# Gate and up projections by Strassen's seven products, in a transformer layer on eight cores

## The diff under test

Gate and up are computed for two blocks of 128 hidden features (a pair) and two halves of 512 tokens at a time. Each of the two weights is taken as a 2 x 2 matrix of blocks A (features out x features in), the tokens as a 2 x 2 matrix X, and the four results come from Strassen's seven products, each of eight matmuls of 128 x 512, so 14 products for a pair. The sums of tokens (`XS1` to `XS7`) are made once; the sums and differences of weight blocks are made on VectorE from the uint8 weights, in a ring of nine slots; two single blocks are cast on ScalarE. Two of the three kinds of PSUM bank are read between products and accumulated further. VectorE makes the results from banks and copies; ScalarE takes silu of gate and scales up; GpSimd multiplies them. Down weights come in chunks of 512 columns, and the down products go chunk by chunk. In the last round GpSimd scales `ACC`, a DMA adds the residual, and the final layer norm has a buffer for each tile, with its scaling split among GpSimd, ScalarE and VectorE.

```diff
+STEPS = ("M4g", "M4u", "M2g", "M2u", "M5g", "M5u", "M3g", "M3u", "M1g", "M1u", "M7g", "M7u", "M6g", "M6u")
+NSLOT = 9
+BANK_A = {"g": 2, "u": 3}
+BANK_B = {"g": 4, "u": 5}
+BANK_E = {"g": 0, "u": 1}
+DOWN_BANKS = (6, 7, 0, 1, 2, 3, 4, 5)
+def down_groups(r):
+    if r < NROUND - 1:
+        return [(t, oc) for oc in range(4) for t in range(NQT)]
+    return [(t, oc) for oc in range(4) for t in range(4)] + [(t, oc) for t in range(4, NQT) for oc in range(4)]
...
         @block.gpsimd
...
+            def hidden(pr, name, half, th, up, gate):
+                e.wait_ge(us_ok, gated(pr, name))
+                e.wait_ge(silu_ok, gated(pr, name))
+                k = (2 * pr + half) % 8
+                e.tensor_tensor(HB[:, k * 1024 + th * 512: k * 1024 + th * 512 + 512],
+                                up, gate, OP.mult).then_inc(h_ok, 1)
+            def residual(t):
+                e.wait_ge(zm_ok, 4 * t + 4)
+                e.dma_start(ACC[:, t * 2048:(t + 1) * 2048], xn_d.ap()[t],
+                            accum_op=OP.add).then_inc(xr_dma[t], 16)
...
         @block.scalar
...
             for pr in range(NPAIR):
...
+                copy_bank(pr, "S4g", "M4g", G0, bank("A", "g"))
+                copy_bank(pr, "S4u", "M4u", U0, bank("A", "u"))
+                if k == 1:
+                    down_cast(4 * r)
+                elif k == 2:
+                    down_cast(4 * r + 1)
+                e.wait_ge(cmb_ok, combo(pr, "Vg"))
+                silu(pr, "C21", G1, 1)
+                silu(pr, "C12", G2, 0)
+                if pr + 1 < NPAIR:
+                    raw_block(pr + 1, "M4g", "g", "A22")
...
+                if k == 3:
+                    down_cast(4 * r + 2)
+                    down_cast(4 * r + 3)
...
         @block.vector
...
+            def operands(c0, c1):
+                e.tensor_tensor(tokens(XS6, c0, c1), tokens(XS3, c0, c1), tokens(XS2, c0, c1),
+                                OP.subtract).then_inc(xop_ok, 1)
+                e.tensor_tensor(tokens(XS1, c0, c1), tokens(XS2, c0, c1), tokens(XS5, c0, c1),
+                                OP.add).then_inc(xop_ok, 1)
+                e.tensor_tensor(tokens(XS7, c0, c1), tokens(XS7, c0, c1), tokens(XS5, c0, c1),
+                                OP.subtract).then_inc(xop_ok, 1)
+                e.tensor_tensor(tokens(XS3, c0, c1), tokens(XS3, c0, c1), tokens(XS5, c0, c1),
+                                OP.add).then_inc(xop_ok, 1)
+            def total(pr, step, w, a, b):
+                n = block_no(pr, step)
...
+                e.scalar_tensor_tensor(slot[n % NSLOT], raw(w, a), -256.0, raw(w, b),
+                                       OP.add, OP.add).then_inc(blk_v, 1)
+            def differ(pr, step, w, a, b):
...
+                e.tensor_tensor(slot[n % NSLOT], raw(w, a), raw(w, b), OP.subtract).then_inc(blk_v, 1)
...
+            def pair(pr):
...
+                total(pr, "M1u", "u", "A11", "A22")
+                differ(pr, "M7g", "g", "A12", "A22")
+                e.wait_ge(cp_ok, copied(pr, "S4g"))
+                e.wait_ge(st_mm, product_done(pr, "M2g"))
+                minus(pr, "C21g", G1, G0, bank("B", "g"))
+                differ(pr, "M7u", "u", "A12", "A22")
...
+                minus(pr, "C21u", U1, U0, bank("B", "u"))
+                differ(pr, "M6g", "g", "A21", "A11")
+                differ(pr, "M6u", "u", "A21", "A11")
+                e.wait_ge(st_mm, product_done(pr, "M3g"))
+                plus(pr, "Vg", G2, bank("B", "g"), G1)
+                minus(pr, "C12g", G2, G2, bank("A", "g"))
...
+            done = 0
+            for n, (t, oc) in enumerate(down_groups(NROUND - 1)):
+                y = YB[t][:, oc * 512:(oc + 1) * 512]
+                e.wait_ge(dn_mm, 32 * (NROUND - 1) + n + 1)
+                e.tensor_tensor(y, ps[DOWN_BANKS[n % 8]][:], wide[:, oc * 512:(oc + 1) * 512],
+                                OP.mult).then_inc(ym_ok, 1)
...
+                if n >= 16 and done < NQT - 1 and n % 2 == 1 and (done < 4 or n >= 4 * done + 7):
+                    y_scale(done)
+                    done += 1
...
         @block.tensor
...
+            def product(pr, step, out, first):
+                n = block_no(pr, step)
+                x = XOP[step[:2]]
+                for dc in range(8):
+                    r = e.matmul(out, slot[n % NSLOT][:, dc * 128:(dc + 1) * 128],
+                                 x[:, dc * 512:(dc + 1) * 512],
+                                 start=(first and dc == 0), stop=(dc == 7), skip_group_check=not first)
+                    if dc == 7:
+                        r.then_inc(st_mm, 1)
+            def pair(pr):
+                fresh = pr % 4 == 0 and pr > 0
+                for w in "gu":
+                    e.wait_ge(blk_a, act_block(pr, "M4" + w))
+                    if pr:
+                        e.wait_ge(cmb_ok, combo(pr - 1, "C11" + w))
+                    if fresh:
+                        e.wait_ge(acc_ok, 8 * pr)
+                    elif pr == 0:
+                        e.wait_ge(rs_ok, 4 * NQT)
+                        e.wait_ge(xs4_ok, 4)
+                    product(pr, "M4" + w, bank("A", w), True)
...
+                for w in "gu":
+                    e.wait_ge(blk_a, act_block(pr, "M3" + w))
+                    e.wait_ge(cmb_ok, combo(pr, "C21" + w))
+                    if pr == 0:
+                        e.wait_ge(xop_ok, 8)
+                    product(pr, "M3" + w, bank("B", w), False)
...
-            for ic in range(NIC):
...
-                proj_gu(ic, w, s4, [0, 1], g_mm)
-                e.wait_ge(u_cast, ic + 1)
-                if k >= 2:
-                    e.wait_ge(h_ok, 2 * (ic - 1))
-                proj_gu(ic, w + 1, s4 + 2, [0, 1], u_mm)
```

More of the change, by code:

```diff
@@ L156, in build_nc @@
         ystd_ok = ent(nc.semaphore("ystd_ok"))
[L157 removed]
+        yn_a = ent(nc.semaphore("yn_a"))
+        yn_p = ent(nc.semaphore("yn_p"))
+        yn_v = ent(nc.semaphore("yn_v"))
         set_ok = ent(nc.semaphore("set_ok"))
@@ L205, in build_nc, with raw, bank @@
         HB = reg(AWa, 16384, 8192, BF16)
-        wbf = [wst[:, i * 2048:(i + 1) * 2048] for i in range(4)]
-        WK = wbf[0]
-        WQ = wbf[1]
+        G0, G1, G2, G3, U0, U1, U2, YJ = [reg(AWa, 2048 * i, 512, F32) for i in range(8)]
+        slot = [wst[:, i * 1024:(i + 1) * 1024] for i in range(NSLOT)]
+        WK = wst[:, 0:2048]
+        WQ = wst[:, 2048:4096]
         WV = wst[:, 4096:8192]
+        def raw(w, which):
+            i = {"A11": 0, "A12": 1, "A21": 2, "A22": 3}[which]
+            return STG[w][:, i * 1024:(i + 1) * 1024]
+        def bank(kind, w):
+            return ps[{"A": BANK_A, "B": BANK_B, "E": BANK_E}[kind][w]][:]
         @block.sync
@@ L242, in _ @@
             load_wd(0)
-            load_wd(1)
-            for ic in range(NIC):
[L245 to L251, removed]
+            for pr in range(NPAIR):
+                r = pr // 4
+                if pr + 1 < NPAIR:
+                    load_g(pr + 1)
+                    load_u(pr + 1)
+                if pr % 4 == 1:
+                    load_wd(4 * r + 1)
+                elif pr % 4 == 2:
+                    load_wd(4 * r + 2)
+                elif pr % 4 == 3:
+                    load_wd(4 * r + 3)
+                    if r + 1 < NROUND:
+                        load_wd(4 * r + 4)
+            for t in range(NQT - 1):
+                if t < 4:
+                    e.wait_ge(yn_p, t + 1)
+                else:
+                    e.wait_ge(yn_a, t - 3)
+                e.dma_start(y_d.ap()[t], YB[t]).then_inc(y_dma, 16)
+            e.wait_ge(yn_v, 1)
+            e.dma_start(y_d.ap()[NQT - 1, :, 0:1024], YB[NQT - 1][:, 0:1024]).then_inc(y_dma, 16)
+            e.wait_ge(yn_a, 4)
+            e.dma_start(y_d.ap()[NQT - 1, :, 1024:2048], YB[NQT - 1][:, 1024:2048]).then_inc(y_dma, 16)
+            e.wait_ge(y_dma, 16 * (NQT + 1))
         @block.gpsimd
@@ L322, in _ @@
+            for t in range(4):
+                y = YB[t]
+                e.wait_ge(ynmr_ok, t + 1)
+                e.tensor_scalar(y, y, yrstd[:, t:t + 1], ynmr[:, t:t + 1], OP.mult, OP.add).then_inc(yn_p, 1)
         @block.scalar
@@ L405, in _, with raw_block, down_cast @@
-            gate_cast(0)
-            gate_cast(1)
+            def raw_block(pr, step, w, which):
+                n = block_no(pr, step)
+                e.wait_ge(g_dma if w == "g" else u_dma, 16 * (pr + 1))
+                if n >= NSLOT:
+                    e.wait_ge(st_mm, n - NSLOT + 1)
+                elif n == 0:
+                    e.wait_ge(pj_mm, PROJ_GROUPS)
+                e.activation(slot[n % NSLOT], raw(w, which), AF.Identity, bias=c128[:]).then_inc(blk_a, 1)
+            def down_cast(ch):
+                r = ch // 4
+                oc = ch % 4
+                e.wait_ge(wd_dma, 16 * (ch + 1))
+                if r == NROUND - 1 and oc >= 2:
+                    dst = WDX[oc - 2]
```

(211 more changed lines are left out.)

408 lines of the change are left out of this document (200 added, 208 removed).

## The computation

```python
x = layernorm(x + attention(x, w_qkv, b_qkv, w_out, b_out))      # x: 4 x 2048 x 2048 float32

def ffn(h, gate_w, gate_scale, up_w, up_scale, down_w, down_scale):
    Wg = (gate_w.astype(float32) - 128.0) * gate_scale[:, None]  # 8192 x 2048
    Wu = (up_w.astype(float32) - 128.0) * up_scale[:, None]      # 8192 x 2048
    Wd = (down_w.astype(float32) - 128.0) * down_scale[:, None]  # 2048 x 8192
    return (silu(h @ Wg.T) * (h @ Wu.T)) @ Wd.T

x = layernorm(x + ffn(x, ...))
```

## Where the time went without the edit

| | us |
|---|---|
| time of the kernel, median of 3 | 2335.8 |
| the three runs | 2334.57, 2779.78, 2335.8 |
| span of the profiled execution, slowest core | 2333.2 |
| spans of the eight cores | 2320.4 to 2333.2 |
| TensorE busy (matmul) | 2217.3 (95%) |
| VectorE busy | 870.7 (37%) |
| ScalarE busy | 685.5 (29%) |
| GpSimd busy | 89.2 (4%) |
| granted TensorE clock, mean of the slowest core | 0.980 |

### One profiled run, no edit

How to read it: one execution, slowest core, us unless ns; L and a number is a source line. 1 busy time by engine, 2 the same in 40 slices (tenths; PEclk the granted TensorE clock), 3 DMA queues, 4 the chain that set the end, 5 groups by cost and what they waited for, 6 DMA issues and landing times.

```text
span 2333.2 us, 33575 instructions; the slowest of 8 cores (2320.4 to 2333.2 us)
## 1 busy us (share of the span) xinstructions
PE 2217.3 (95%) x13024; PEld 1180.9 (51%) x13024; DVE 870.7 (37%) x1851; ACT 685.5 (29%) x790; POOL 89.2 (4%) x101
## 2 busy tenths in 40 slices
PE   3899999999999779999999999999999999999993
PEld 1567766776677434444444444444444444444441
DVE  0155555555555645323213213123123122134454
ACT  0243434343434321331230320420511411312323
POOL 2000000000000123100000000000000000000000
PEclk9999999999999889999999999999999999999997
DMA  9613122222131564320120110110200200201312
GB/s 170 90 19 55 19 38 37 38 37 38 19 55 20 84 152 154 135 73 19 37 63 10 55 55 1 58 52 1 82 28 7 79 24 19 73 19 55 110 53 108
DMA packets 40586, 130.47 MB, mean 56 GB/s; under 512 B 4208, under 2 KB 12400, under 8 KB 35056
## 3 DMA queue, kind: packets, MB, share of 16 engines
q0 software_dynamic: 19984, 68.16, 13.9%
q1 hardware_dynamic: 20448, 60.16, 8.1%
HBM read 153.48 MB, written 16.78 MB: 73 GB/s over the span
## 4 chain that ended last, share of the span: by engine, by line
PE 92%; DMA 2%; DVE 2%; issue 1%; ACT 1%; another core or an unknown queue 0%; POOL 0%; DVEq 0%; ACTq 0%; POOLq 0%
PE ps L784 38%; PE ps L843 15%; PE ps L631 10%; PE ps L657 9%; PE ps L772 5%; PE ps L645 5%; PE ps L699 3%; PE ps L674 3%; PE ps L741 3%; PE ps L829 2%; DMA AXa<-xkv 2%; DVE AZa L595 1%; ACT wst L433 1%; DVE AZa L600 0%; DMA wst<-wqk 0%
## 5 line engine op out<-in xcount | busy, mean ns | idle before, releaser
L784 PE MATMUL ps<-AZa,wst 128*128 128x512 bf16 x4096 | 885.5, 379 | 3.0 <-DVE AZa L514 3.0
L784 PEld LDWEIGHTS ps<-AZa,wst 128*128 128x128 bf16 x4096 | 400.6, 98 | 486.1 <-issue 3.3
L843 PE MATMUL ps<-AZa,AWa 128*128 128x512 bf16 x1792 | 391.8, 381 | 6.6 <-DVE AZa L595 6.6
L421 ACT ACTIVATE gsb<-ps,gsc_s 128x512 f32<-128x512 f32 x128 | 81.0, 683 | 933.2 <-PE ps L784 933.2
L562 DVE SCALAR_TENSOR_TENSOR AWa<-ps,usc_s,gsb 128x512 bf16<-128x512 f32 x128 | 90.2, 747 | 699.8 <-PE ps L784 699.8
L843 PEld LDWEIGHTS ps<-AZa,AWa 128*128 128x128 bf16 x1792 | 175.8, 98 | 221.3 <-issue 12.7
L631 PE MATMUL ps<-AXa,wst 128*128 128x512 bf16 x1024 | 239.0, 388 | 44.9 <-DMA AXa<-xkv 39.5
L657 PE MATMUL ps<-wst,AXa 128*128 128x256 bf16 x2048 | 233.4, 273 | 0.0
L657 PEld LDWEIGHTS ps<-wst,AXa 128*128 128x128 bf16 x2048 | 200.3, 98 | 29.8 <-issue 0.3
L587 DVE TENSOR_TENSOR AXa<-ps,AXa 128x512 f32<-128x512 f32 x192 | 130.5, 690 | 189.5 <-PE ps L843 167.2
L631 PEld LDWEIGHTS ps<-AXa,wst 128*128 128x128 bf16 x1024 | 101.7, 100 | 167.7 <-issue 55.5
(11 more groups left out here) (65 smaller groups left out, 1182.0 us busy)
## 6 DMA issues: line engine op xcount, KB each, us to landing
stg<-wgu SPq DMA_DIRECT2D x64, 512.0 KB, 3.6
wst<-wqk POOLq DMA_DIRECT2D x32, 512.0 KB, 6.2
stg<-wd SPq DMA_DIRECT2D x64, 256.0 KB, 2.6
AXa<-xkv POOLq DMA_DIRECT2D x16, 512.0 KB, 46.7
wst<-wv POOLq DMA_DIRECT2D x8, 1024.0 KB, 8.3
AXa<-wout POOLq DMA_DIRECT2D x8, 1024.0 KB, 31.4
AWa<-xq SPq DMA_DIRECT2D x8, 1024.0 KB, 6.0
xn<-AWa POOLq DMA_DIRECT2D x8, 1024.0 KB, 4.2
```

What stands on the lines that cost most here:

```text
L784: r = e.matmul(ps[bank + th][:], wbf[w][:, dc * 128:(dc + 1) * 128], XNT[:, dc * 1024 + th * 512: dc * 1024 + th * 512 + 512], start=(dc = ...
L843: r = e.matmul(ps[bank][:], HB[:, kk * 1024 + t * 128: kk * 1024 + t * 128 + 128], WD[:, kk * 2048 + b * 512: kk * 2048 + b * 512 + 512], ...
```

## Timing with the edit

The edit saved 4.0% of the run time.

| | before | after |
|---|---|---|
| time, median, us | 2335.3 | 2240.5 |
| span of the profiled execution, slowest core, us | 2333.2 | 2238.7 |
| TensorE busy, us | 2217.3 (95%) | 2109.6 (94%) |
| VectorE busy, us | 870.7 (37%) | 1369.5 (61%) |
| ScalarE busy, us | 685.5 (29%) | 850.6 (38%) |

The ratio of the times is 0.9595, 95% interval 0.958 to 0.961: 95 us less, where 122 us less were forecast.

What follows compares the result with a forecast made beforehand. The prediction took TensorE to set the time, at 216 ns a matmul. Its terms, -110.6 for matmuls, -30 for the end and +19 of costs, summed to -122 us: 2214 us, range 2195 to 2258.

Steps and rivals of the forecast that it cites:

- Matmuls: Gate and up on TensorE: 512 of 4096 matmuls go at 0.216 us each, 110.6 us less, all on the path.
- Waits in 448 short products: Gate and up products on TensorE: extra waits in 448 short products cost 4 us.
- Round ends: Seven round ends, where TensorE now waits for the last accumulation: about 1 us each, 7 us more.
- Start of the feed-forward: Building the operand sums at the start of the feed-forward costs 8 us.
- End: After the last gate and up matmul: 55 us plus some 13, not 99, so 30 us less.
- Both fit, and each bank is free at least 3 us before its next product: Per pair of 24.2 us: VectorE needs 18.4 us, GpSimd 4.5 us; PSUM banks are free at least 3 us early.
- a rival at 2400 us for all 32 pairs: Slow uint8 weight sums or GpSimd's reads make VectorE need 30 us a pair, adding 186 us; slower given 0.03.

## Looking back

### Why the prediction was right in direction and 27 us off

The main cause of the outcome, 95 us less, is the number of matmuls, as predicted. TensorE bounds the kernel at 216 ns for a matmul of 128 x 512, and the seven products leave out 512 of 4,096. A round's gate and up part fell from 110.5 to 96.85 us. With one product computed twice, so that there are 4,096 again, the kernel took 2339 us, 98 us longer than the changed kernel, and a ratio of 1.0057 (1.0001 to 1.0113) to the kernel before. Point by point:

- **Matmuls, -110.6 us forecast.** 8 x (110.51 - 96.85) = 109.3 us by the rounds without waits. Right.
- **Waits in 448 short products, +4 us forecast.** None: a round's 56 products, 448 matmuls in 96.85 us, take 216 ns a matmul.
- **Round ends, +7 us forecast.** Seven gaps of 0.94 us: 6.6 us. Right.
- **Start of the feed-forward, +8 us forecast.** TensorE waits 4.9 us for the transposed tokens, which stand behind the operand sums in VectorE's queue. The stage up to the first down product fell by 8.8 us, 4.9 us less than a round's 13.7 us.
- **End, -30 us forecast, to 68 us.** It fell by 20 us, to 78.6 us. TensorE ran its 55.3 us without a gap, as said; but 23 us and not 13 passed after it, since VectorE's queue was 13 us behind. Part of that is a conflict with GpSimd: VectorE's additions of two operands in SBUF took 2.0 us and not 0.69 while GpSimd scaled a finished tile. With that scaling left out the stage was 5.3 us shorter (73.9 to 68.6 us, up to the issue of the last store). The rest, some 5 us, is statistics and small operations, argued from the rows and not tested.
- **"Both fit, and each bank is free at least 3 us before its next product".** This is the step that failed. It held in seven rounds and not in the last, where the gate and up part took 120.1 us, 23.3 us more. The forecast said that the engines' work fits in a pair's 24.2 us. It gave GpSimd four products a pair, 4.5 us, and left out what the last round adds: eight multiplications of the accumulator and two DMA issues for each pair. GpSimd was busy 70.6 us of the last round's 120. It also priced VectorE's weight sums at 1.15 us from float32 rows; from uint8 they took 1.23 us alone and 1.51 us in the mean over the kernel (sums 1.65, differences 1.35), up to 2.3 us beside a GpSimd operation. In the rounds without waits that was 19.8 us of VectorE a pair and not 18.4, and fitted.

Together: -109.3 for the matmuls, +6.6, +4.9, -20.0 and +23.3 for the last round are the 94.5 us between the spans. Of the 27 us that the forecast was off, about 23 are the last round and 10 the end; two costs that came out smaller than forecast, the waits and the start, took back 7. That these partly made good the misses is luck.

What the 23.3 us are: 15.8 us of further idle time of TensorE (it waits 7.8 us for VectorE's combinations and 7.0 us for ScalarE's copies, which wait for GpSimd's products, the rest at two more combinations), and 7.4 us in which its matmuls ran longer (104.2 us busy against 96.8). The granted clock was 0.89 to 0.95 in these stretches and 1.00 in the rounds without waits. After an idle time of 3.9 us the matmuls came 0.43 us apart for a while, with a granted clock of 0.50: the lower of the clock's two levels, 1.2 GHz. By the Trainium skill ("TensorE: Matmul & The Clock Gate", Part 1) an idle TensorE falls to 1.2 GHz and has to be busy for a while before it is back; the trace agrees. With the residual's DMAs left out, waits of 1.3 to 2.5 us, 5.3 us in all, left the granted clock at 1.00 and made no matmul longer.

Why GpSimd's multiplications reach TensorE, by runs: left out, they give the round its 96.85 us again and the kernel 2212.7 us. The residual's DMAs left out, with the multiplications there, give 102.4 us and 2219 us. So the two act together. With the DMAs at 4 KB in place of 1 MB and in their places the round still took 112 to 114 us, and one VectorE difference still took 7.71 us; with the DMAs at full size but issued after the run of multiplications it took 103.8 us and the kernel 2218 to 2220 us. The order in GpSimd's queue matters, more than the traffic. Elsewhere VectorE and GpSimd alternate, each about 1 us longer than alone. With a DMA issue ahead of the run, five GpSimd operations pass in a row while VectorE waits. Three pairs of the last round had VectorE differences beside such a run: in two of them one difference took 7.6 to 7.7 us, in the third two took 5.6 us, which take 2.4 us alone. The traffic adds nothing clear of the spread of the cores to a pipeline on time (101.3 to 103.9 us with it, 102.0 to 103.3 us without) and 6 to 8 us to a late one, where the weight loads go out behind the residual's DMAs: VectorE and ScalarE then wait 8.5 and 8.2 us for weights, against 0.3 and 1.2 us with the DMAs at 4 KB. Why the turn is lost after the issue is open: the trace shows that it is, and not by what. The semaphore wait ahead of the DMA isn't it, since the run without the DMAs kept that wait and the turns.

The Trainium skill ("SBUF — State Buffer", "Who interferes with whom") says that a VectorE instruction with two SBUF inputs and a GpSimd instruction that reads SBUF contend for a shared port, held for a whole instruction, while a VectorE instruction with at most one SBUF input, outside the modes that use both port pairs, doesn't contend with GpSimd. The traces agree: sums of two SBUF operands went from 1.23 to 2.3 us and additions from 0.69 to 2.0 us, and combinations of a PSUM bank with an SBUF operand stayed at 0.67 to 0.70 us beside GpSimd. With this rule applied to the last round alone, instead of a rival at 2400 us for all 32 pairs, a loss could have been foreseen, though not its size: by the rule VectorE waits for one GpSimd instruction, and in the trace a difference waited for five and took 7.71 us, and the measurement decides.

### What to carry to other kernels

Saving matmuls pays one to one where TensorE is the bound, if the added work of the other engines is budgeted by stage: the last stage, where extra work meets the regular load, needs a sum of its own. Count an operation of VectorE with two SBUF operands at two to three times its length wherever GpSimd works too (1.23 to 2.3 us, 0.69 to 2.0 us here), or give it one PSUM operand. Try GpSimd's DMA issues behind its runs of operations, not ahead of them: with that move alone the last round took 103.8 and not 120.1 us, and the changed kernel about 2219 and not 2240.5 us.

### What the runs showed of the hardware

- Turns between VectorE and GpSimd are not always fair: an operation of VectorE that takes 1.21 us alone took 7.71 us, waiting for five GpSimd operations (1.58 us, then 5.22 us for four) right after a DMA issue of GpSimd, with 1 MB and with 4 KB behind it; with the issue moved, the four took 8.88 us and VectorE's operation 2.28 us.
- Waits and semaphores at every eighth matmul cost TensorE nothing that the trace shows: 216 ns a matmul in groups of 8 as in groups of 32.
- Idle times of up to 3.9 us, 15.8 us in all, cost TensorE about half as much again in slower matmuls, 7.4 us, at a granted clock of 0.94 over the last round; idle times of up to 2.5 us, 5.3 us in all, cost nothing on top (clock 1.00).
- Residual DMAs of 1 MB, issued just ahead of the weight loads, made the gate loads land in 6.6 us in the median; they landed in 3.6 us with 4 KB in place of 1 MB, and with the loads issued ahead of the residual.
- GpSimd's scaling of a finished tile (128x2048, float32, 2.05 us) lengthened the VectorE addition beside it from 0.69 to 2.0 us, about 5 us over four tiles.
